# Two decoder layers on one core: the order of all steps from a planner's clock per engine, with every weight folded ahead of the cross attentions

### What does this kernel compute?

```python
x = x + L0_attn(layernorm(x))    # 16 heads of 16: softmax(q k / 4 + slope * rel, causal) v, projected
x = x + L0_xattn(layernorm(x))   # 16 heads of 64 over 77 context rows
x = x + L0_ffn(layernorm(x))     # weights cut to -1, 0, 1, activations to 8 bits, silu gate, 1024 wide
x = x + L1_attn(layernorm(x))    # 16 heads of 16: (q k)^2 times gated decay, causal, divided by its sum
x = x + L1_xattn(layernorm(x))   # 8 heads of 64 over the same context
x = x + L1_ffn(layernorm(x))     # weights and activations to blockwise fp4, silu gate, 704 wide
```

### What does the change do?

The yields no longer carry a cost but a `Need`: the engine that the next step runs on, the engine that consumes it, the steps it depends on, and the buffers it takes. `Plan.add` keeps a clock per engine: a step begins when its engine and all its inputs are free and lasts what a table of costs says. `run` always advances the stream whose need can begin first. Each part of the work (projections, loads, maxima, exponentials, weighing, powers, squaring, ...) is a stream of its own over all batches, and so is each tile of a phase; `Ring.take` takes the buffer that is free first. `merged`, `pipelined`, `chain`, the phases and their totals are dropped. One stream, `others`, has all foldings ahead of the first cross attention. Three TensorE steps (`gate_projected`, `bit_up`, `fp4_up`) get waits of their own for inputs. What an instruction computes, its shape and its type stay.

```diff
-LN_COST, START_COST = 4000, 8000
-FRONT0, FRONT1, VALUES, MAXIMA, EXPS, OUT, POWERS = 18800, 23900, 6800, 10400, 19500, 8000, 22500
...
+PE_F32, PE_BF16, PE_TURN = 0.84, 0.42, 109
+ACT_BASE, ACT_COL, DVE_BASE, DVE_COL, POOL_BASE, POOL_COL = 190, 0.82, 150, 1.05, 120, 2.8
+DRAIN, SIGNAL, DMA_ISSUE, DMA_LANDS = 200, 60, 70, 2600
...
+    row_scores=lambda s: s.width * PE_BF16 + 56 * s.diag, max_turned=lambda s: 60,
...
+    cross_x_turned=lambda s: 2 * PE_TURN, cross_scores=lambda s: 2 * s.size * M * PE_F32,
...
+    row_max=lambda s: dve(s.width), max_parts=lambda s: 1100, max_rows=lambda s: 220, y_normed=lambda s: dve(16, C) + 60,
...
+LOADS = dict(cross_load=17000, tern_load=10000, fp4_load=16000, tern_raw=6000, fold_stored=2600, q_rows=6500, k_rows=7500, x_load=13000, attn_w_load=9000)
+AHEAD = 900
...
     def take(self):
-        at = self.idle.pop(0)
+        at = min(self.idle, key=lambda i: self.freed_by[i].end if self.freed_by[i] else 0.0)
+        self.idle.remove(at)
...
     def add(self, kind, engine, **f):
         s = Step(kind, engine, **f)
         self.steps.append(s)
+        links = [s.src, s.src2, s.src3, s.over, s.over2, s.bank_after, *s.free]
...
+        begin = max([self.busy[engine]] + [x.end for x in links if x])
+        if kind in COST and kind not in LOADS:
+            cost = COST[kind](s)
+            self.busy[engine] = begin + cost
+            s.end = begin + cost + SIGNAL + (DRAIN if engine == "tensor" else 0)
...
+    def when(self, need):
+        t = self.busy[need.engine]
+        if need.then:
+            t = max(t, self.busy[need.then] - AHEAD)
+        for s in need.steps:
...
+                t = max(t, s.end)
+        for ring in need.rings:
...
+            t = max(t, ring.when())
+        return t + need.after
+
+    def run(self):
+        while self.streams:
+            first, at = None, None
+            for stream in self.streams:
+                t = self.when(stream[1])
+                if t is not None and (at is None or t < at):
+                    first, at = stream, t
...
+            need = next(first[0], None)
...
     def row_maxima(self, n):
...
-                    bank, freed = self.banks.take()
-                    mm = self.add("row_scores", "tensor", i=i, h=h, t=t, k0=half * HALF, width=width, diag=diag,
-                                  many=self.operands[n], bank=bank, bank_after=freed)
...
-                    yield 0.42 * width + (50 if diag else 0)
+                    yield Need("tensor", "vector", ("operands%d" % n,), (self.banks,), after=MAXIMA_LATE)
+                    mm = self.in_bank("row_scores", i=i, h=h, t=t, k0=half * HALF, width=width, diag=diag,
+                                      many=self.operands[n])
...
+    def tiles(self, tile, name):
+        self.tiles_done = 0
+        for t in range(NT):
+            self.stream(tile(t, 20.0 * t))
...
+    def others(self):
+        yield from self.cross_weights(0)
+        yield from self.ternary_weights()
+        yield from self.cross_weights(1)
+        yield from self.fp4_weights()
+        for l in range(2):
+            for b in range(BATCH):
+                yield from self.cross_attention(l, b)
+                yield from (self.bitlinear_ffn(b) if l == 0 else self.fp4_ffn(b))
...
     def everything(self):
-        phases = [(chain(self.opening(), self.first_layer(0)), OPENING + ROUND0,
-                   chain(self.cross_weights(0), self.ternary_weights()), WEIGHTS0)]
-        for b in range(1, BATCH):
-            phases.append((self.first_layer(b), ROUND0 if b < BATCH - 1 else LAST0, self.after_attention(0, b - 1), CROSS0 + FFN0))
-        phases[1] = (*phases[1][:2], chain(phases[1][2], self.cross_weights(1)), phases[1][3] + WEIGHTS1)
-        phases[2] = (*phases[2][:2], chain(phases[2][2], self.fp4_weights()), phases[2][3] + WEIGHTS_FP4)
...
+        for generator in (self.projections(), self.loads(), self.maxima(), self.exponentials(), self.weighing(), self.powers(),
+                          self.squaring(), self.diagonals(), self.decaying(), self.decaying_values(), self.weighing_powers(),
+                          self.others()):
+            self.stream(generator)
+        self.run()
...
+FRONT_LATE, MAXIMA_LATE, SCORES_LATE, WEIGHTS_LATE = 0.0, 300.0, 200.0, 0.0
```

More of the change, by code:

```diff
@@ L46 @@
 NPR = 12
-DEPTH = 2
 def truncated_parts(v, n):
@@ L90 @@
     inc: int = 1
+    end: float = 0.0
     n: int = 0
@@ L128, in __init__, with when @@
         self.idle, self.freed_by = list(range(n)), [None] * n
+    def when(self):
+        return min(self.freed_by[i].end if self.freed_by[i] else 0.0 for i in self.idle)
     def take(self):
-        at = self.idle.pop(0)
+        at = min(self.idle, key=lambda i: self.freed_by[i].end if self.freed_by[i] else 0.0)
+        self.idle.remove(at)
         return at, self.freed_by[at]
@@ L136, in release @@
         self.idle.append(at)
[L139 to L168, removed]
@@ L185, with __init__ @@
+LOADS = dict(cross_load=17000, tern_load=10000, fp4_load=16000, tern_raw=6000, fold_stored=2600, q_rows=6500, k_rows=7500, x_load=13000, attn_w_load=9000)
+AHEAD = 900
+class Need:
+    def __init__(self, engine, then=None, steps=(), rings=(), after=0.0):
+        self.engine, self.then, self.steps, self.rings, self.after = engine, then, steps, rings, after
 class Plan:
@@ L187, in __init__ @@
         self.mem = mem
-        self.steps = []
+        self.steps, self.known, self.streams = [], {}, []
+        self.busy = {e: 12000.0 for e in ("tensor", "vector", "scalar", "gpsimd", "sync")}
         self.banks = Ring(RING)
@@ L212, in add @@
         self.steps.append(s)
+        links = [s.src, s.src2, s.src3, s.over, s.over2, s.bank_after, *s.free]
+        links += [m[0] if isinstance(m, tuple) else m for m in s.many]
+        if kind == "near_weighed":
+            links += s.vd.values()
+        begin = max([self.busy[engine]] + [x.end for x in links if x])
[3 more added lines that the diff above has]
+            s.end = begin + cost + SIGNAL + (DRAIN if engine == "tensor" else 0)
+        else:
+            self.busy[engine] = begin + DMA_ISSUE * s.inc // 16
+            s.end = self.busy[engine] + LOADS.get(kind.rstrip("0123"), DMA_LANDS)
         return s
@@ new lines, in run @@
+    def run(self):
[5 more added lines that the diff above has]
+                    first, at = stream, t
+            assert first, [(s[0].__name__, [x for x in s[1].steps if isinstance(x, str) and x not in self.known]) for s in self.streams]
+            need = next(first[0], None)
+            if need:
+                first[1] = need
+            else:
+                self.streams.remove(first)
@@ L233, in attention_front @@
     def attention_front(self, l, b):
+        late = FRONT_LATE
+        yield Need("vector", steps=("x%d,%d" % (l, b),), after=late)
         stats = self.stats(b, "a")
-        yield LN_COST
         ahead = []
@@ L238, in attention_front @@
             if t < NT:
-                slot, over = self.xn["a"].take()
-                ahead.append(self.normed(b, "a", t, 2, slot, stats, over))
+                yield Need("vector", steps=(stats,), rings=(self.xn["a"],), after=late)
+                ahead.append(self.normed(b, "a", t, 2, stats))
                 if t == 0:
@@ L243, in attention_front @@
             xn = ahead.pop(0)
-            bank, freed = self.banks.take()
-            tr = self.add("xn_turned", "tensor", t=xn.t, slot=xn.slot, src=xn, bank=bank, bank_after=freed)
+            yield Need("tensor", "scalar", (xn, self.xnT_free), (self.banks,), after=late)
+            tr = self.in_bank("xn_turned", t=xn.t, slot=xn.slot, src=xn)
             self.xn["a"].release(xn.slot, tr)
[L247 to L250, removed]
+            done = self.out_of_bank("xnT_copied", "scalar", t=xn.t, src=tr, over=self.xnT_free)
+        if l == 1:
+            yield from self.gates(b, done)
         for side in range(2):
@@ L253, in attention_front, with cutting @@
                 for half in range(2):
[L254 to L258, removed]
-                    slot, over = self.parts.take()
[L260 to L267, removed]
+                    yield Need("tensor", "scalar", (done, self.attn_w), (self.banks, self.parts), after=late)
+                    mm = self.in_bank("qk_projected", side=side, j=j, half=half, src=done, src2=self.attn_w)
+                    slot, over = self.parts.take()
+                    hi = self.add("qk_high", "scalar", l=l, side=side, j=j, half=half, slot=slot, src=mm, bank=mm.bank, over=over)
+                    self.stream(self.cutting(l, b, hi))
+    def cutting(self, l, b, hi):
+        late = FRONT_LATE
+        yield Need("vector", steps=(hi,), rings=(self.rests,), after=late)
         slot, over = self.rests.take()
@@ L299, in gates @@
-            mm = self.add("gate_projected", "tensor", half=half, bank=bank, bank_after=freed)
```

(170 more changed lines are left out.)

820 lines of the change are left out of this document (364 added, 456 removed).

### Where does the old version spend its time?

The page is one execution under the profiler, slowest core; times in us unless marked ns, Lnnn a source line. Parts: engine busy times, 40 slices in busy tenths (PEclk is TensorE's granted clock), DMA queues, the critical chain, the costliest instruction groups (busy, mean ns, idle before and its releaser), DMA issues. The chain is left out here.

```text
span 3076.7 us, 42665 instructions
## 1 busy us (share of the span) xinstructions
PE 2433.1 (79%) x15968; PEld 1416.3 (46%) x16030; DVE 1929.6 (63%) x4585; ACT 1444.1 (47%) x3177; POOL 734.1 (24%) x1088
## 2 busy tenths in 40 slices
PE   4898879878789777688779877887888688978767
PEld 2444435435455333344345544544555355645445
DVE  2655566586465787555865578657655675667567
ACT  2465434334433343233545666645655465655411
POOL 0010012000012002220024332443434344435322
PEclk8999889988899897889989879888998799989889
DMA  6243321102402102311211211121121221110000
GB/s 172 58 114 90 88 76 45 34 25 49 125 21 44 44 12 68 84 27 24 65 36 33 54 44 40 24 70 24 30 48 43 58 44 32 39 51 8 26 29 14
DMA packets 95373, 154.71 MB, mean 50 GB/s; under 512 B 12062, under 2 KB 79782, under 8 KB 88542
## 3 DMA queue, kind: packets, MB, share of 16 engines
q1 hardware_dynamic: 87358, 120.85, 17.0%
q0 software_dynamic: 7808, 31.13, 3.2%
HBM read 102.92 MB, written 49.02 MB: 49 GB/s over the span
## 5 line engine op out<-in xcount | busy, mean ns | idle before, releaser
L1504 ACT ACTIVATE prob<-bank 128x512 f32<-128x512 f32 (+3 forms) x768 | 345.2, 496 | 424.7 <-PE bank L1156 225.8
L1782 DVE TENSOR_REDUCE row_max<-bank 128x1 f32<-128x512 f32 (+3 forms) x768 | 381.6, 550 | 254.4 <-PE bank L1142 214.6
L1530 ACT ACTIVATE prob<-prob 128x512 f32<-128x512 f32 (+3 forms) x768 | 367.4, 522 | 122.0 <-DVE prob L1822 119.9
L1139 PE MATMUL bank<-SK,SQ 102*128 102x512 bf16 (+3 forms) x768 | 247.5, 361 | 100.5 <-DMA SK<-const_ones_rows 35.6
L1822 DVE TENSOR_SCALAR prob<-bank 128x512 int32<-128x512 int32 (+3 forms) x384 | 200.1, 550 | 174.1 <-PE bank L1217 174.0
L2055 POOL TENSOR_TENSOR prob<-prob,Y 128x128 f32<-128x128 f32 x512 | 236.0, 484 | 278.3 <-ACT prob L1530 276.5
L1156 PE MATMUL bank<-SQ,SK 105*128 105x512 bf16 (+3 forms) x768 | 249.9, 358 | 52.7 <-DVE row_max L1782 20.8
L1217 PE MATMUL bank<-SQ,SK 96*128 96x512 bf16 (+3 forms) x768 | 210.4, 355 | 99.1 <-DVE prob L1822 68.2
L1304 PE MATMUL bank<-arena 128*128 128x385 f32 (+2 forms) x640 | 258.7, 532 | 32.1 <-DMA arena<-VO_dram 17.7
L1326 PE MATMUL bank<-arena 128*128 128x256 f32 (+1 forms) x960 | 231.9, 396 | 2.7 <-DVE arena L1857 1.4
L1525 ACT ACTIVATE prob<-bank 128x512 f32<-128x512 f32 (+3 forms) x384 | 187.0, 487 | 68.8 <-PE bank L1217 67.7
(11 more groups left out here) (226 smaller groups left out, 4744.5 us busy)
## 6 DMA issues: line engine op xcount, KB each, us to landing
qk_dram<-qk_parts SPq DMA_DIRECT2D x128, 192.0 KB, 2.8
SQ<-qk_dram SPq DMA_DIRECT2D x32, 384.0 KB
SK<-qk_dram SPq DMA_DIRECT2D x32, 384.0 KB
SQ<-qk_dram SPq DMA_DIRECT2D x32, 256.0 KB
SK<-qk_dram SPq DMA_DIRECT2D x32, 256.0 KB
A_dram<-arena SPq DMA_DIRECT2D x48, 154.0 KB
VO_dram<-arena SPq DMA_DIRECT2D x48, 154.0 KB
arena<-fp_gu_dram POOLq DMA_DIRECT2D x4, 1408.0 KB, 7.0
```

The costliest lines, as they stand in the source:

```text
L1139: mm = e.matmul(bank[:, 0:s.width], mem.SQ[s.i][0:MAX_ROW, s.h, s.t * P:(s.t + 1) * P], mem.SK[s.i][0:MAX_ROW, s.h, s.k0:s.k0 + s.width], ...
L1504: e.activation(prob[s.slot][:, 0:s.width], banks[s.bank][:, 0:s.width], ACT.Exp).then_inc(S["exps"], 1)
L1530: e.activation(p, p, ACT.Square, bias=EPS_POW / 2, scale=0.5).then_inc(S["squares"], 1)
L1782: e.reduce_max(mem.row_max[:, s.h, s.t, s.half:s.half + 1], banks[s.bank][:, 0:s.width], AX.X).then_inc(S["row_max"], 1)
```

### What were the times without the change?

| | |
|---|---|
| median time | 3075.89 us |
| profiled execution: its time / its span | 3077.95 us / 3076.7 us |
| mean granted TensorE clock | 0.892 of full |
| TensorE matmul (PE) busy | 2433.1 us, 79% |
| TensorE weight load (PEld) busy | 1416.3 us, 46% |
| VectorE (DVE) busy | 1929.6 us, 63% |
| ScalarE (ACT) busy | 1444.1 us, 47% |
| GpSimd (POOL) busy | 734.1 us, 24% |

### What did the forecast say?

The prediction took TensorE to bound the kernel, busy 2433.11 of 3076 us; 250 us of its idle time between 300 and 2800 us would go, opening and end about unchanged: 3076 - 250, some 2815 us, 8 in 10 between 2660 and 2990.

### Faster or slower?

The kernel now needs 1.1% more time.

The kernel took 3111.28 us, the median of four runs (3106.61 to 3113.44), against 3078.11 us for the kernel before in the same comparison. The ratio is 1.0107, with a 95% interval of 1.0079 to 1.0134: about 1% slower, where 2815 us were forecast.

What follows compares the result with a forecast made beforehand.

Steps and rivals of the forecast that it cites:

- TensorE would run late against the plan, which would hurt little: TensorE's queue: five heads of cross scores priced 647 ns against 1.62 us; inputs mostly ready, so lateness hurts little.
- The end, one batch's cross attention and FFN alone, would stay about as it is: End of the kernel: one batch's cross attention and FFN alone, TensorE busy 88.45 of 126 us, about unchanged.
- The rival that the prediction named: Underpriced TensorE lets attention run ahead, leaving two or three batches' cross attention and FFN; about 3150 us; slower 0.15.
- About half of the 498 us idle between 300 and 2800 us would go, 250 us: TensorE from 300 to 2800 us: of roughly 498 us idle, about half goes through reordered queues, 250 us.
- The three waits it named: TensorE's queue waits: 68.2 us for VectorE's absolute values, 33.1 us for row maxima, 29.4 us for GpSimd's normalising.
- the stretch from 1050 to 1300 us: Worst middle stretch: TensorE busy 176.74 of 250 us, VectorE 190.05, as fixed shares piled VectorE work there.
- 2433 us of TensorE work would stay: TensorE over the whole kernel: no arithmetic is removed, so its 2433 us of work stay.
- The opening would hardly gain, as the foldings add latency there: First 150 us, TensorE 56 us idle: hardly gains, as the weights only add latency there.

### Why was the prediction wrong?

**The main cause.** The kernel took 3111.28 us, 1.1% more than before, where 2815 us were forecast. Attention runs ahead of the rounds (a round is one batch's cross attention and FFN; they share an arena and follow one another), and three rounds are left alone at the end: 597 us with TensorE 66% busy, where the kernel before leaves one, 186 us. TensorE's idle time behind attention rose from 59 to 201 us and so used up the 140 us by which it fell ahead of that (585 to 445). The plan lets this happen because it prices TensorE too low. With those three prices raised by 1.79 and nothing else changed, the kernel took 2994.85 us, 2.8% faster than before instead of 1.1% slower, and all of the 118 us between the two profiled spans is TensorE idle time behind attention (201 to 83 us).

**TensorE would run late against the plan, which would hurt little.** This step failed, and it is the one that turned the sign. The mispricing was seen (647 ns in the plan for 1.62 us measured on cross scores; the plan has 1385 us of TensorE work in all, where 2466 us were measured), but it was judged by the waits inside a queue, and there it did do little harm. What it changes is which stream goes next. The greedy choice takes whatever can begin first; when TensorE looks free for much of the time (the low prices plan 1385 us of work in 2521 us), that is decided by when inputs and consumers come free, and attention, with eleven streams, can have something ready more often than the one chain of rounds, which works through eight tiles with two buffers each. When TensorE looks short, many candidates can begin at the same instant, its clock, and the small lateness given to attention's scores and maxima (200 and 300 ns) lets the rounds go first. That this lateness is needed was shown: with the prices up and the lateness zero the kernel took 3134.1 us and three rounds stood alone again. Counted in the plan, ties between a round's and an attention's step at TensorE's clock rise from 178 to 410 of 4265 choices when the prices go up, and the rounds take 284 of these 410; without the lateness they take none of 373. That attention wins with low prices because its many streams are ready more often is read from the code and was not tried by itself.

**The end, one batch's cross attention and FFN alone, would stay about as it is.** Failed: 186 us became 597. The rival that the prediction named was just this, two or three rounds left for the end and some 3150 us; being slower at all was given 0.15. That rival should have carried the forecast, since the prediction itself had found the price that leads to it, and since nothing in a greedy choice looks ahead to the end. It could have been read off ahead of any run, as each engine executes the list in its order: the plan itself puts attention's last product with the values at 2063 of its 2521 us, and in the trace 22 of the 24 tiles of the last three rounds begin behind it. With the prices raised it is 8 tiles, and the plan's own times are 2662 of 2914 us.

**About half of the 498 us idle between 300 and 2800 us would go, 250 us.** The mechanism was right and the size too large. The three waits it named fell from 130.7 us in total to 14.3 (with all that the same three steps wait for, from 251.7 to 102.5), and the stretch from 1050 to 1300 us rose from 176.74 to 217.36 us busy. But new waits came up in their place: the turning of the 8-bit hidden tiles waits for VectorE (45.3 us), the product of decayed values for ScalarE's copies out of its bank (43.3 us), the turning of the row maxima for VectorE (42.8 us). Over the same stretch under attention, 300 to 2513 us, TensorE gained 75 us of busy time. And with the end mended by the raised prices the kernel is 84 us faster than before, a third of the 250.

**2433 us of TensorE work would stay.** Off by up to 33 us: busy time is 2465.8 us for the same work, and 2462.1 with the prices up, so it is not the lone rounds. Part of it, up to some 26 us (an estimate: 62 matmuls of 400 to 437 ns), is that the trace of the kernel before lacks the records of 62 matmuls. The order does move the busy time, though: the same 16030 matmuls, all recorded, took 2462.1 us with the prices up and 2509.6 with low prices and a lateness of 600 ns. The product of decayed values grew most against before (152.6 to 190.9 us). Why its matmuls take more busy time in the new order was not tried and is open.

**The opening would hardly gain, as the foldings add latency there.** It gained 12.5 us of busy time in the first 150 us (94.37 to 106.91), which matters little. Putting the foldings first was not the cause of the loss: with the two foldings put back behind the first rounds and nothing else changed the kernel was slower still (3201.94 us), and with the prices up putting them back made no difference (2993.21 against 2994.85 us).

### What carries over to other kernels?

A planner's prices decide more than its forecast of the end: in a greedy choice among streams they decide who falls behind, so price the engine that is short from the trace first, and then look in the list, ahead of any run, for the place at which each stream ends. Count idle time separately where two kinds of work run together and where one is left alone: here idle time fell by 140 us in the first and rose by 142 us in the second, and the total of busy time alone (79% before and after) hides it. Look also at how long each stretch is: a part of the 140 us had only moved to the end. Settle ties on purpose: with the prices raised but nothing in favour of the rounds the kernel took 3134.10 us. When a prediction finds a mispriced resource, ask what it changes in the choice, not only what it delays.

### What did the runs show of the hardware?

The granted clock of TensorE was lower behind attention than under it in all seven traces: 0.82 to 0.87 of full against 0.88 to 0.91, each a mean over stretches at the two levels, 2.4 and 1.2 GHz. Up to 2515 us the changed kernel has TensorE 82% busy at 0.90, behind that 66% busy at 0.83. The busy share alone doesn't give the clock: the first 150 us of the kernel before were 63% busy (94.37 us) at 0.89. The last lone round, the same 488 matmuls, in windows of the kernel before:

```profile
2893.00:3077.00 184.00, 125.97 (x488) 86.48 (x488) 124.37 (x299) 31.97 (x80) 51.65 (x55) 0.87 0.08 28
```

and of the kernel after:

```profile
2910.00:3112.00 202.00, 133.44 (x488) 90.25 (x488) 121.01 (x288) 32.65 (x80) 48.31 (x53) 0.83 0.07 24
```

It took 7.5 us more of TensorE's time in the kernel after, at the lower clock, and 10.5 us more of idle time; that the clock accounts for all of the 7.5 us is not shown. The wait of the fp4 tiles' first transposes for GpSimd grew from 11.4 to 28.4 us in it.

The Trainium skill, "TensorE: Matmul & The Clock Gate", Part 1, says that the clock falls to half when the engine has been little busy and returns to full when it is busy; the traces agree in direction, with the 0.90 and 0.83 above.
